# One column of nearly each block of router rows taken from the SBUF table instead of gathered from HBM

## The chip, the cores and the metric

The kernel runs on one core of a Trainium2 chip. The metric is the time of one execution on the device in microseconds, the median of several runs. All shapes and the graph come from the inputs below; the kernel is written by hand in Bass, with one instruction stream per engine and semaphores between them.

## What is computed

The reference, cut to what matters. A graph layer with 200,000 edges adds sums of transformed rows to x. The second part routes each of 6250 rows to two of four experts; its scores come from an attention over 131,072 random edges and the self loops.

```python
x = x + segment_sum((layernorm(x) @ W.T + b)[dst], src)          # 6250 nodes, 200,000 edges sorted by dst
z = layernorm(x)
h = (z @ W_gat).reshape(M, 4, 4)                                  # heads x experts
src = concat([edge_index[0], loops]); dst = concat([edge_index[1], loops])   # 131,072 edges
a_src = (h * att_src).sum(-1); a_dst = (h * att_dst).sum(-1)
e = leaky_relu(a_src[src] + a_dst[dst], 0.2)
ee = exp(e - segment_max(e, dst)[dst])
alpha = ee / (segment_sum(ee, dst)[dst] + 1e-16)
agg = segment_sum(h[src] * alpha[:, :, None], dst) + b_gat
scores = layernorm(agg).reshape(..., 4, 4).mean(1)
w = softmax(top_k(scores, 2))
for ei in range(4):
    g = where(topk_i == ei, w, 0).sum(-1)
    out = out + g * (gelu(z @ W1[ei] + b1[ei]) @ W2[ei] + b2[ei])
return x + out
```

## The kernel before

The first 2188 us sort the edges of both graphs, gather 1564 tiles of rows for the graph layer and sum them with one-hot matmuls. Then DVE writes `table`, [128, 50, 24] in f32: for each of 50*128 nodes the 16 values of h, a_src and a_dst. Node n*128+p stands in partition p at place n. SP stores the table to HBM as `tab_d`.

From there two things run side by side until about 3537 us.

The router. The edges, sorted by target, lie in 1073 columns of 128 edges. A column is one indirect DMA of GpSimd (line 707) that fetches 128 rows of 24 values from `tab_d` into `edge_ring`. The columns are grouped in 36 blocks of `GW` = 30 (the last has 23); the ring has three parts, one for each of GG = 3 blocks of a round, and there are NCH = 12 rounds. `gather_block` waits until the part's indices lie ready (`slot_ready`) and the block of the round before has been stored (`block_stored`). `router_block` on DVE waits for the last gather of its block (`gat_in`, lines 1597 to 1598), scans along the columns, hands exponents to ScalarE (`block_expo`), waits for the Exp (`block_exp`, line 1616), scans the sums and releases SP's store of the block (`block_summed`, line 598).

The experts. A chunk of four tiles of 128 rows is one round; `expert_chunk` exists on TensorE and on ScalarE. For each of four experts TensorE computes the up matmuls of four parts f into banks 0 and 1 (line 1084), ScalarE applies Gelu (line 893), TensorE computes the down matmuls of the four tiles into banks 2 and 3 (lines 1093 and 1094), ScalarE copies the output (line 898), and SP stores it. After the outputs of experts 0, 1 and 2 ScalarE does the Exp of the router's block 0, 1 or 2 of the round (line 902), and only then goes on to the next expert. All queues run in the order in which they are written.

After the last block GpSimd gathers 49 columns of sums (line 724), DVE computes the gates, and TensorE and DVE weigh the outputs of the experts.

`ps` is the whole PSUM, `big` one large SBUF tensor that holds the nodes and the areas of sorts and router, `gathered`, `mid` and `late` are reused areas; `late` holds `table`, and the expert inputs `xc`.

## Time and profile before

| | us |
|---|---|
| median of 3 runs | 3685.77 (3684.28 to 3686.68) |
| profiled execution | 3684.18 |
| its span, first to last instruction | 3682.4 |
| first phase, until the first router gather | 2188 |
| router gathers, first to last start | 2187.9 to 3535.1 |
| from the last gather's start to the end | 147 |
| TensorE, DVE, ScalarE, GpSimd busy | 2496.6, 2058.2, 1424.8, 2636.3 |

The mean granted clock of TensorE was 0.847 of its full speed. In the profile a row of a group names line, engine, operation, output and inputs, and says how long the engine was busy in it and how long it stood idle ahead of it, with what ended the wait. "issue" is time in which an engine waited for nothing that the profile shows. The share of busy time says little here: GpSimd is busy for 72% of the span, and the rest of its time in the router's stretch is the gap between two of its DMAs.

### The profile page before, as it was taken

Reading aid. Unit: us, or ns where it says so; the run is one execution under the profiler, and the core shown is the slowest. Engines: PE = TensorE matmul, PEld = TensorE weight load, DVE = VectorE, ACT = ScalarE, POOL = GpSimd, SP = SyncE. Lnnn points to the kernel's source line nnn. Section 1 sums busy time; section 2 is a strip of 40 time slices with the busy share of each in tenths; the row PEclk is TensorE's granted clock in tenths of the full one; section 3 lists DMA queues with packets and bytes.
Section 4 is the critical chain, followed back from the end, with each engine's and each line's share of the span. In section 5 each row is a group of like instructions: output and inputs, shape, how many; then the busy total and the mean of one; then the engine's idle time right before and its main releaser. Section 6 shows DMA issues by size and latency. Waiting matters only on the chain.

```text
span 3682.4 us, 50262 instructions
## 1 busy us (share of the span) xinstructions
PE 2496.6 (68%) x8581; PEld 1541.0 (42%) x8581; DVE 2058.2 (56%) x5644; ACT 1424.8 (39%) x4241; POOL 2636.3 (72%) x2760
## 2 busy tenths in 40 slices
PE   3777767776767766667666668776557676576746
PEld 2444444454444444444444445443334333343425
DVE  8868788877776777777767653323222222323246
ACT  4357666654444444444444313222122221222214
POOL 3467777777777777777777767777777777777761
PEclk8878999888888888888888868998888888898978
DMA  5134444444444444444444442222212222222236
GB/s 160 45 105 116 116 115 114 115 110 115 116 116 116 116 115 116 116 116 116 115 115 115 125 121 74 50 47 41 45 35 45 46 45 41 40 45 41 50 127 251
DMA packets 183449, 346.81 MB, mean 94 GB/s; under 512 B 50076, under 2 KB 115813, under 8 KB 183248
## 3 DMA queue, kind: packets, MB, share of 16 engines
q0 software_dynamic: 111008, 238.19, 26.9%
q1 hardware_dynamic: 70976, 105.23, 8.0%
q8 instruction: 78, 1.28, 0.1%
q14 instruction: 123, 1.01, 0.1%
q10 hardware_dynamic: 1264, 1.11, 0.1%
HBM read 284.17 MB, written 60.17 MB: 94 GB/s over the span
## 4 chain that ended last, share of the span: by engine, by line
POOL 39%; DMA 23%; issue 18%; DVE 7%; PE 7%; SPq 4%; ACT 1%; DVEq 0%; POOLq 0%; ACTq 0%
POOL big L707 28%; DMA gathered<-h_d,big 22%; POOL gathered L692 10%; PE ps L1046 4%; SPq L540 4%; POOL big L724 1%; DVE big L1469 1%; PE ps L967 1%; ACT junk L768 1%; DVE big L1158 1%; DVE big L1159 1%; DVE big L1198 1%; PE ps L989 0%; DVE big L1188 0%; DVE big L1742 0%
## 5 line engine op out<-in xcount | busy, mean ns | idle before, releaser
L692 POOL DMA_INDIRECT gathered<-h_d,big x1564 | 1485.3, 950 | 493.3 <-issue 279.4
L1046 PE MATMUL ps<-gathered,mid 128*128 x3512 | 1275.5, 499 | 572.3 <-SPq L537 336.5
L707 POOL DMA_INDIRECT big<-tab_d,big x1073 | 1021.4, 952 | 327.0 <-issue 327.0
L1046 PEld LDWEIGHTS ps<-gathered,mid 128*128 128x128 f32 x3512 | 723.5, 228 | 942.2 <-issue 813.1
L1084 PE MATMUL ps<-late,weights 128*128 128x512 f32 (+1 forms) x832 | 411.0, 645 | 390.2 <-ACT gathered L893 383.4
L1469 DVE TENSOR_TENSOR big<-big,ps 128x280 f32 x878 | 387.7, 442 | 373.0 <-PE ps L1046 357.8
L757 ACT ACTIVATE ps<-big 128x576 f32<-128x576 f32 (+3 forms) x342 | 222.2, 650 | 668.7 <-DVEq L1509 606.4
L1598 DVE COPY big<-flags 128x30 int32 x33 | 6.4, 192 | 797.0 <-DMA big<-tab_d,big 797.0
L1446 DVE SCALAR_TENSOR_TENSOR mid<-ps,big,step_rows 128x256 f32<-128x256 f32 x878 | 415.1, 473 | 37.9 <-DVE big L1159 22.8
L1084 PEld LDWEIGHTS ps<-late,weights 128*128 128x128 f32 x832 | 166.9, 216 | 610.5 <-ACT gathered L893 413.8
L1093 PE MATMUL ps<-weights,gathered 128*128 128x256 f32 x1568 | 391.1, 392 | 39.1 <-ACT gathered L893 39.1
L849 ACT ACTIVATE oh_lo<-digit_axis,big 128x128 bf16<-128x128 f32 x1024 | 395.4, 386 | 0.0
L848 ACT ACTIVATE oh_hi<-digit_axis,big 128x64 bf16<-128x64 f32 x1024 | 341.1, 333 | 31.9 <-PE ps L1052 31.8
L1093 PEld LDWEIGHTS ps<-weights,gathered 128*128 128x128 f32 x1568 | 282.3, 190 | 158.2 <-ACT gathered L893 80.3
L1455 DVE BATCH_NORM_STATS2 big<-big x580 | 247.8, 427 | 103.4 <-DVE big L1159 32.0
L1158 DVE TENSOR_TENSOR big<-big,ps 128x576 f32<-128x576 f32 (+3 forms) x342 | 249.8, 730 | 12.7 <-ACT ps L757 12.0
L1159 DVE TENSOR_TENSOR big<-big,ps 128x576 f32<-128x576 f32 (+3 forms) x342 | 249.6, 730 | 0.0
L898 ACT ACTIVATE mid<-ps 128x1024 f32<-128x1024 f32 (+1 forms) x52 | 50.6, 974 | 510.0 <-PE ps L1094 510.0
L893 ACT ACTIVATE gathered<-ps,b1s 128x512 f32<-128x512 f32 (+1 forms) x208 | 133.9, 661 | 196.5 <-PE ps L1084 195.6
L843 ACT ACTIVATE step_rows<-big 128x2 f32 x878 | 165.3, 190 | 68.6 <-DVE mid L1446 43.5
L1052 PE MATMUL ps<-oh_hi,oh_lo 128*128 128x64 bf16 x1024 | 171.5, 205 | 0.0
L1052 PEld LDWEIGHTS ps<-oh_hi,oh_lo 128*128 128x128 bf16 x1024 | 112.2, 110 | 93.3 <-issue 11.9
(307 smaller groups left out, 1935.6 us busy)
## 6 DMA issues: line engine op xcount, KB each, us to landing
gathered<-h_d,big POOLq DMA_INDIRECT x1564, 2.8
y_d<-mid SPq DMA_DIRECT2D x48, 512.0 KB, 2.8
big<-tab_d,big POOLq DMA_INDIRECT x1073, 2.4
sums_d<-big SPq DMA_DIRECT2D x35, 360.0 KB, 2.3
weights<-y_d SPq DMA_DIRECT2D x12, 1024.0 KB, 9.5
h_d<-gathered SPq DMA_DIRECT2D x25, 280.0 KB, 2.2
xT_d<-gathered SPq DMA_DIRECT2D x25, 256.0 KB
big<-in_x SPq DMA_DIRECT2D x3, 2048.0 KB, 10.2
```

Source lines behind the costliest of these rows:

```text
L692: nc.gpsimd.indirect_dma_start(gathered[:, n % RING, t, :], None, h_d[:, :], bass.IndirectOffsetOnAxis(ap=tile_cols[c][:, at:at + 1], axis ...
L707: nc.gpsimd.indirect_dma_start(edge_ring[:, g, q, :], None, tab_d[:, :], bass.IndirectOffsetOnAxis(ap=gat_slot[:, g, q:q + 1], axis=0)).th ...
L848: nc.scalar.activation(oh_hi[:, q % HQ, :], digit_axis[:, 0:64], ACT.Sign, bias=dig_hi[:, q:q + 1])
L849: nc.scalar.activation(oh_lo[:, q % HQ, :], digit_axis[:, :], ACT.Sign, bias=dig_lo[:, q:q + 1]).then_inc(digit_ready, 1)
L1046: last = nc.tensor.matmul(ps_step[k % PRING], onehot[:, k % RING, t, :], flat[:, bass.ds(slot + t * DX, DX)], start=(t == 0), stop=(t == W ...
L1052: nc.tensor.matmul(ps_hist, oh_lo[:, q % HQ, :], oh_hi[:, q % HQ, :], start=False, stop=False).then_inc(digit_done, 1)
L1084: last = nc.tensor.matmul(bank(f % 2)[:, 0:T], w1s[:, e, k, f * P:(f + 1) * P], xc[:, 0:tiles, k * P:(k + 1) * P], start=(k == 0), stop=(k ...
L1093: nc.tensor.matmul(y, hidden[:, e % 2, f, n * P:(n + 1) * P], w2s[:, e, f, :], start=(f == 0), stop=False)
L1158: V.tensor_tensor(tlo, lo, hi, ALU.min)
L1159: last = V.tensor_tensor(thi, lo, hi, ALU.max)
L1446: V.scalar_tensor_tensor(out=onehot[:, k % RING, :, :], in0=ps_iota.unsqueeze(1).to_broadcast([P, WIN, P]), scalar=block_base[:, k:k + 1], ...
L1469: V.tensor_tensor(nodes[:, bass.ds(col, DX)], nodes[:, bass.ds(col, DX)], ps_step[k % PRING], ALU.add).then_inc(step_added, 1)
```

## The change

For 34 of the 36 blocks (all but the first and the last) GpSimd gathers 29 columns, and the last column of the block is picked out of `table` on the chip. A node's index was split when the indices were made: `low_of` keeps its lower seven bits (the partition in the table), `high_of` the place from 0 to 49. The steps, in time order for the pick of block k+1, while block k is worked on:

- DVE, at the start of block k: `low_hot` = (column number == low_of), [128 edges, 128].
- TensorE, in expert e after the up matmuls: turns it by a matmul with the identity into bank 7; ScalarE copies it to `low_hot_t`.
- TensorE, after the second tile's down matmuls: three matmuls `low_hot_t` by the flat table, 1200 columns (512, 512, 176), into banks 4 to 6: for each edge the 50 rows of its partition.
- DVE, between the exponents of block k and the wait for its Exp (`choose`): masks the 50 places with (place == high_of), reading PSUM, and sums them up into `picked_rows`, [128, 24].
- DVE, at the start of block k+1, after the comparison for k+2: copies the picked rows into the ring.

`scratch` lays the masked products over the areas that the sort used (`oh_hi`, `oh_lo`, `junk`); `step_iota` and `stats` are reused in the same way. The loops lose a round at an end where that round differs (DVE's first; TensorE's first and last; ScalarE's last).

```diff
@@ constants, tensors
+    PICKS = 1
+    PREPS = GG * NCH - 2
...
+        scratch = sb("scratch", [P, 64 * HQ // 2 + P * HQ // 2 + (RAW_W[1] + 1) // 2])
+        products = scratch[:, 0:NBP * ROW].rearrange("p (n f) -> p n f", f=ROW)
+        picked_rows = scratch[:, NBP * ROW:NBP * ROW + PICKS * ROW].rearrange("p (m f) -> p m f", f=ROW)
...
+        low_hot = step_iota[:, 0:PICKS * P].rearrange("p (m c) -> p m c", m=PICKS)
+        low_hot_t = step_iota[:, PICKS * P:2 * PICKS * P].rearrange("p (m c) -> p m c", m=PICKS)
...
+        ps_pick = ps[:, 4 * 512:4 * 512 + NBP * ROW]
@@ GpSimd
             for g in range(GG):
-                gather_block(0, g, GW, True)
+                gather_block(0, g, GW - PICKS if g else GW, True)
             with pool.Fori(1, NCH - 1) as i:
                 for g in range(GG):
-                    gather_block(i, g, GW, False)
+                    gather_block(i, g, GW - PICKS, False)
             for g in range(GG):
-                gather_block(NCH - 1, g, block_width(NCH - 1, g), False)
+                gather_block(NCH - 1, g, GW - PICKS if g < GG - 1 else LAST_W, False)
@@ ScalarE, expert_chunk
+                    if e in picks:
+                        act.wait_ge(low_turned, (i - 1) * GG + e + 1)
+                        nc.scalar.activation(low_hot_t, bank(7)[:, 0:PICKS * P].rearrange("p (m c) -> p m c", m=PICKS),
+                                             ACT.Copy).then_inc(low_copied, 1)
                     act.wait_ge(down_done, i * EXP + e + 1)
@@ TensorE
+            def pick(j, m):
+                pe.wait_ge(rows_chosen, j * PICKS + m + 1)
+                flat_table = table.rearrange("p n f -> p (n f)")
+                for a in range(0, NBP * ROW, 512):
+                    b = min(a + 512, NBP * ROW)
+                    last = nc.tensor.matmul(ps_pick[:, a:b], low_hot_t[:, m, :], flat_table[:, a:b], start=True, stop=True)
+                last.then_inc(rows_picked, 1)
...
+                    j = (i - 1) * GG + e
+                    if e in picks:
+                        pe.wait_ge(low_ready, j + 1)
+                        for m in range(PICKS):
+                            last = nc.tensor.transpose(bank(7)[:, m * P:(m + 1) * P], low_hot[:, m, :], ident[:, :])
+                        last.then_inc(low_turned, 1)
                     pe.wait_ge(act_done, (i * EXP + e + 1) * FC)
...
-                    last.then_inc(down_done, 1)
+                        if n == tiles - 1:
+                            last.then_inc(down_done, 1)
+                        if n == 1 and e in picks:
+                            pe.wait_ge(low_copied, j + 1)
+                            pick(j, 0)
@@ DVE, indices (first phase)
+                    if low.shape[1] > 1:
+                        for where, index in ((low_of, low), (high_of, at)):
+                            done(V.tensor_copy(where.rearrange("p (b m) -> p b m", m=PICKS), listed(index)))
@@ DVE, router_block
+            def choose(j, m):
+                at = j * PICKS + m
+                dve.wait_ge(rows_picked, at + 1)
+                dve.wait_ge(rows_chosen, at + 1)
+                V.scalar_tensor_tensor(out=products, in0=iota_c[:, 0:NBP].unsqueeze(2).to_broadcast([P, NBP, ROW]),
+                                       scalar=high_of[:, bass.ds((j + 1) * PICKS + m, 1)],
+                                       in1=ps_pick.rearrange("p (n f) -> p n f", f=ROW),
+                                       op0=ALU.is_equal, op1=ALU.mult).then_inc(rows_masked, 1)
+                dve.wait_ge(rows_masked, at + 1)
+                V.tensor_reduce(picked_rows[:, m, :], products.rearrange("p n f -> p f n"), axis=AX.X, op=ALU.add).then_inc(rows_chosen, 1)
...
-                dve.wait_ge(gat_in[g], i * (16 * GW) + 16 * width)
+                if prepares:
+                    for m in range(PICKS):
+                        last = V.tensor_scalar(low_hot[:, m, :], iota_c[:, :], low_of[:, bass.ds((k + 1) * PICKS + m, 1)], None, ALU.is_equal)
+                    last.then_inc(low_ready, 1)
+                if picked:
+                    for m in range(1, PICKS):
+                        choose(k - 1, m)
+                dve.wait_ge(gat_in[g], i * (16 * (GW - PICKS)) + 16 * (width - PICKS if picked and g else width))
+                if picked:
+                    dve.wait_ge(rows_chosen, k * PICKS + 1)
+                    V.tensor_copy(rows[:, GW - PICKS:GW, :], picked_rows)
...
+                if prepares:
+                    choose(k, 0)
                 dve.wait_ge(block_exp, k + 1)
```

What stands on GpSimd between the row of the table's first use and the last gathers, before; the loop from `UNCONDITIONAL_BRANCH` on runs 10 times, L707 is the gather:

```order
L698 DMA big<-tab_d,head_i 128x24
L707 DMA big<-tab_d,big 128x24 x90
L713 UNCONDITIONAL_BRANCH
L713 ISA
L704 REGISTER_ALU
L707 DMA big<-tab_d,big 128x24 x30
L702 REGISTER_ALU
L707 DMA big<-tab_d,big 128x24 x30
L702 REGISTER_ALU
L707 DMA big<-tab_d,big 128x24 x30
L713 REGISTER_ALU
L713 COMPARE_AND_BRANCH
L707 DMA big<-tab_d,big 128x24 x83
```

The same place on GpSimd now (the gather is L722):

```order
L713 DMA big<-tab_d,head_i 128x24
L722 DMA big<-tab_d,big 128x24 x88
L728 UNCONDITIONAL_BRANCH
L728 ISA
L719 REGISTER_ALU
L722 DMA big<-tab_d,big 128x24 x29
L717 REGISTER_ALU
L722 DMA big<-tab_d,big 128x24 x29
L717 REGISTER_ALU
L722 DMA big<-tab_d,big 128x24 x29
L728 REGISTER_ALU
L728 COMPARE_AND_BRANCH
L722 DMA big<-tab_d,big 128x24 x81
```

Each block has one gather fewer, the first and the last excepted; nothing else on this engine moved.

DVE in the first block, from the difference of the maxima (`exps`) on, before:

```order
L1614 TENSOR_TENSOR big<-big 128x30x4 [waits block_steps]
L1615 TENSOR_TENSOR big<-big 128x30x4
L1616 REGISTER_ALU
L1617 COPY big<-big 128x30x4 [waits block_exp]
L1618 COPY big<-big 128x4
L1620 TENSOR_TENSOR big<-big 128x30x4 x4
```

DVE at that place now, up to the start of the next block:

```order
L1681 TENSOR_TENSOR big<-big 128x30x4 [waits block_steps]
L1682 TENSOR_TENSOR big<-big 128x30x4
L1632 SCALAR_TENSOR_TENSOR scratch<-iota_c,stats,ps 128x1200 [waits rows_chosen,rows_picked]
L1637 TENSOR_REDUCE scratch<-scratch 128x24 [waits rows_masked]
L1686 COPY big<-big 128x30x4 [waits block_exp]
L1687 COPY big<-big 128x4
L1689 TENSOR_TENSOR big<-big 128x30x4 x4
L1691 COPY big<-big 128x30x4
L1693 SCALAR_TENSOR_TENSOR big<-big 128x120
L1697 SCALAR_TENSOR_TENSOR big<-big 128x30 [waits block_steps]
L1697 SCALAR_TENSOR_TENSOR big<-big 128x30 x19
L1699 COPY big<-big 128x20 [waits block_steps]
```

The multiply and the reduction of the pick stand ahead of the wait for the Exp.

TensorE in an expert of a full chunk, from the last up matmuls (L1084) to the down matmuls of the four tiles (L1093, L1094), before:

```order
L1084 MATMUL ps<-late,weights 128x512 [waits act_done]
L1084 MATMUL ps<-late,weights 128x512
L1087 ISA
L1093 MATMUL ps<-weights,gathered 128x256 [waits y_copied,act_done]
L1093 MATMUL ps<-weights,gathered 128x256 x3
L1094 MATMUL ps<-b2s,ones 128x256
L1093 MATMUL ps<-weights,gathered 128x256 x4
L1094 MATMUL ps<-b2s,ones 128x256
L1093 MATMUL ps<-weights,gathered 128x256 x4
```

TensorE at that place now, in expert 0 of the first full chunk:

```order
L1112 MATMUL ps<-late,weights 128x512 [waits act_done]
L1112 MATMUL ps<-late,weights 128x512
L1122 MATMUL ps<-ident,step_iota 128x128 [waits low_ready]
L1130 MATMUL ps<-weights,gathered 128x256 [waits y_copied,act_done]
L1130 MATMUL ps<-weights,gathered 128x256 x3
L1131 MATMUL ps<-b2s,ones 128x256
L1130 MATMUL ps<-weights,gathered 128x256 x4
L1131 MATMUL ps<-b2s,ones 128x256
L1101 MATMUL ps<-late,step_iota 128x512 [waits rows_chosen,low_copied]
L1101 MATMUL ps<-late,step_iota 128x512
L1101 MATMUL ps<-late,step_iota 128x176
L1130 MATMUL ps<-weights,gathered 128x256 x4
```

The turn with its wait for DVE stands ahead of the down matmuls, and the pick between the second and the third tile.

## Rows read from the trace of the kernel before

**Rows 1.** The page's chain that ended last, shares by line, first row.

```profile
POOL big L707 28%; DMA gathered<-h_d,big 22%; POOL gathered L692 10%; PE ps L1046 4%; SPq L540 4%; POOL big L724 1%; DVE big L1469 1%; PE ps L967 1%; ACT junk L768 1%; DVE big L1158 1%; DVE big L1159 1%; DVE big L1198 1%; PE ps L989 0%; DVE big L1188 0%; DVE big L1742 0%
```

**Rows 2.** Line 707: durations, GpSimd's idle time ahead, who waited for it (us, times).

```profile
L707 POOL DMA_INDIRECT big<-tab_d,big x1073: 940/944/1374, 2187.9 to 3535.1; - x179
...
  issue: 327.0, 1073
...
  DVE big L1598: 797.0, 32
```

**Rows 3.** Line 902, the Exp on ScalarE: what it waited for.

```profile
  DVE big L1615: 338.6, 22
```

**Rows 4.** Timeline of DVE: start, us, line, operation; three single instructions.

```profile
2182.03 1.41 DVE L1523 TENSOR_TENSOR late<-big,rstd 128x1200 f32<-128x1200 f32 x1
...
2223.58 0.28 DVE L1569 TENSOR_SCALAR big<-iota_c,head_node 128x128 f32<-128x128 f32 x1
...
3634.20 1.05 DVE L1719 TENSOR_REDUCE big<-big 128x132 f32<-128x528 f32 x1
```

**Rows 5.** Timeline near 3566 us: GpSimd, DVE, TensorE.

```profile
3566.26 2.13 POOL L724 DMA_INDIRECT big<-sums_d,end_idx  x1 [0.30 <-issue]
...
3566.08 1.50 DVE L1660 SCALAR_TENSOR_TENSOR big<-iota_c,head_node,big 128x1225 f32<-128x1225 f32 x1
...
3567.63 4.45 PE L1111 MATMUL ps<-big 128*128 128x500 f32 x6 [2.05 <-DVE big L1660]
```

**Rows 6.** Timeline near 2220 us: DVE and GpSimd.

```profile
2220.50 1.26 DVE L1562 TENSOR_REDUCE small<-flags 128x1 f32<-128x1073 f32 x1
2220.63 0.94 POOL L707 DMA_INDIRECT big<-tab_d,big  x1 [0.30 <-issue]
```

**Rows 7.** Timeline of DVE, one block: first step, after the Exp, last.

```profile
2642.08 0.18 DVE L1598 COPY big<-flags 128x30 int32 x1 [27.29 <-DMA big<-tab_d,big]
...
2646.78 0.22 DVE L1617 COPY big<-big 128x120 f32<-128x120 f32 x1 [0.47 <-ACT big L902]
...
2652.41 0.18 DVE L1630 COPY big<-big 128x20 f32<-128x20 f32 x1
```

**Rows 8.** Timeline of GpSimd within the same block.

```profile
2648.38 0.94 POOL L707 DMA_INDIRECT big<-tab_d,big  x1 [0.30 <-issue]
2649.63 1.17 POOL L707 DMA_INDIRECT big<-tab_d,big  x1 [0.30 <-issue]
2651.11 0.94 POOL L707 DMA_INDIRECT big<-tab_d,big  x1 [0.30 <-issue]
```

**Rows 9.** The page's costliest groups: gathers and DVE in the first phase.

```profile
L692 POOL DMA_INDIRECT gathered<-h_d,big x1564 | 1485.3, 950 | 493.3 <-issue 279.4
...
L1469 DVE TENSOR_TENSOR big<-big,ps 128x280 f32 x878 | 387.7, 442 | 373.0 <-PE ps L1046 357.8
...
L1446 DVE SCALAR_TENSOR_TENSOR mid<-ps,big,step_rows 128x256 f32<-128x256 f32 x878 | 415.1, 473 | 37.9 <-DVE big L1159 22.8
...
L1158 DVE TENSOR_TENSOR big<-big,ps 128x576 f32<-128x576 f32 (+3 forms) x342 | 249.8, 730 | 12.7 <-ACT ps L757 12.0
```

**Rows 10.** Timeline of ScalarE (Exps) and TensorE in the first two rounds.

```profile
2271.66 0.40 ACT L902 ACTIVATE big<-big 128x240 f32<-128x240 f32 x1
...
2291.23 0.40 ACT L902 ACTIVATE big<-big 128x240 f32<-128x240 f32 x1
...
2348.64 0.40 ACT L902 ACTIVATE big<-big 128x240 f32<-128x240 f32 x1
...
2269.13 3.70 PE L1084 MATMUL ps<-late,weights 128*128 128x512 f32 x8
...
2278.60 2.00 PE L1093 MATMUL ps<-weights,gathered 128*128 128x256 f32 x8 [0.78 <-ACT gathered L893]
```

**Rows 11.** Timeline of SP and GpSimd; the page's DMA issues (KB, us to landing).

```profile
2278.05 0.34 SPq L598 DMA_DIRECT2D sums_d<-big  x1
...
2301.02 0.94 POOL L707 DMA_INDIRECT big<-tab_d,big  x1 [0.30 <-issue]
...
sums_d<-big SPq DMA_DIRECT2D x35, 360.0 KB, 2.3
```

**Rows 12.** Busy time by stretch: PE, PEld, DVE, ACT, POOL; granted clock, DMA.

```profile
2410.00:3536.00 1126.00, 744.01 (x2240) 409.50 (x2240) 290.29 (x1408) 236.62 (x290) 852.93 (x897) 0.85 0.21 43
```

More of the change, by code:

```diff
@@ L254, in gnn_ffn_kernel @@
         zero_bf = sb("zero_bf", [P, P], BF16)
-        oh_hi = sb("oh_hi", [P, HQ, 64], BF16)
-        oh_lo = sb("oh_lo", [P, HQ, P], BF16)
         digit_axis = sb("digit_axis", [P, P])
@@ L281, in gnn_ffn_kernel @@
         stats = sb("stats", [P, NBP, 6])
+        pick_at = stats[:, :, :].rearrange("p n s -> p (n s)")
+        LISTED = GG * NCH - 1
+        low_of = pick_at[:, 0:LISTED * PICKS]
+        high_of = pick_at[:, LISTED * PICKS:2 * LISTED * PICKS]
+        listed = lambda a: a[:, 0:LISTED * GW].rearrange("p (b q) -> p b q", q=GW)[:, :, GW - PICKS:GW]
         mv = sb("mv", [P, NBP, 2])
@@ L351, in gnn_ffn_kernel @@
         gat_in = [s(f"gat_in{g}") for g in range(GG)]
+        low_ready, low_turned, low_copied = s("low_ready"), s("low_turned"), s("low_copied")
+        rows_picked, rows_masked, rows_chosen = s("rows_picked"), s("rows_masked"), s("rows_chosen")
         xc_in, up_done, act_done, down_done, y_copied = (s("xc_in"), s("up_done"), s("act_done"),
@@ L649, in _ @@
                            allow_small_or_imprecise_dtypes=True).then_inc(consts, 1)
-            nc.gpsimd.iota(step_iota[:, :], [[1, C_STEPS[1]]], base=0, channel_multiplier=0,
+            nc.gpsimd.iota(step_iota[:, 0:C_STEPS[1]], [[1, C_STEPS[1]]], base=0, channel_multiplier=0,
                            allow_small_or_imprecise_dtypes=True).then_inc(consts, 1)
@@ L885, in _, with expert_chunk @@
             copy_xT2(UNITS - 1, 0, False)
-            def expert_chunk(i, tiles, first, blocks):
+            def expert_chunk(i, tiles, first, blocks, picks=()):
                 for e in range(EXP):
@@ L904, in _ @@
             expert_chunk(0, REST, True, False)
-            with act.Fori(1, NCH + 1) as i:
-                expert_chunk(i, CHT, False, True)
+            with act.Fori(1, NCH) as i:
+                expert_chunk(i, CHT, False, True, range(GG))
+            expert_chunk(NCH, CHT, False, True, range(1))
             act.wait_ge(run_expo, 1)
@@ L1074, in _, with expert_chunk @@
             turn_x(UNITS - 1, 0, xn2_ready, xn2_turned, False, xT2_ready)
-            def expert_chunk(i, tiles, first):
+            def pick(j, m):
[5 more added lines that the diff above has]
+                last.then_inc(rows_picked, 1)
+            def expert_chunk(i, tiles, first, picks=(), rest=()):
                 T = tiles * P
@@ L1086, in expert_chunk @@
                         last.then_inc(up_done, 1)
+                        if f == 1 and e in rest:
+                            for m in range(1, PICKS):
+                                pick((i - 1) * GG + e - 1, m)
+                    j = (i - 1) * GG + e
[4 more added lines that the diff above has]
+                        last.then_inc(low_turned, 1)
                     pe.wait_ge(act_done, (i * EXP + e + 1) * FC)
@@ L1094, in expert_chunk @@
                         last = nc.tensor.matmul(y, ones[0:1, :], b2s[0:1, e, :], start=False, stop=True)
-                    last.then_inc(down_done, 1)
+                        if n == tiles - 1:
[3 more added lines that the diff above has]
+                            pick(j, 0)
             expert_chunk(0, REST, True)
-            with pe.Fori(1, NCH + 1) as i:
-                expert_chunk(i, CHT, False)
+            expert_chunk(1, CHT, False, range(GG), range(1, GG))
+            with pe.Fori(2, NCH) as i:
+                expert_chunk(i, CHT, False, range(GG), range(GG))
+            expert_chunk(NCH, CHT, False, range(1), range(2))
             pe.wait_ge(tails_ready, 1)
@@ L1581, in _, with router_block @@
             done(last)
-            def router_block(i, g, more, width=GW):
+            def choose(j, m):
[8 more added lines that the diff above has]
+                V.tensor_reduce(picked_rows[:, m, :], products.rearrange("p n f -> p f n"), axis=AX.X, op=ALU.add).then_inc(rows_chosen, 1)
+            def router_block(i, g, more, width=GW, picked=True, prepares=True):
                 k = i * GG + g
@@ L1595, in router_block @@
                 rows = edge_ring[:, g, 0:width, :]
-                dve.wait_ge(gat_in[g], i * (16 * GW) + 16 * width)
+                if prepares:
[3 more added lines that the diff above has]
+                if picked:
+                    for m in range(1, PICKS):
+                        choose(k - 1, m)
[3 more added lines that the diff above has]
+                    V.tensor_copy(rows[:, GW - PICKS:GW, :], picked_rows)
                 if more:
@@ L1633, in _ @@
             dve.wait_ge(table_stored, 16)
-            with dve.Fori(0, NCH - 1) as i:
+            dve.sem_inc(rows_chosen, 1)
+            for g in range(GG):
+                router_block(0, g, True, GW, g > 0)
+            with dve.Fori(1, NCH - 1) as i:
                 for g in range(GG):
@@ L1638, in _ @@
             for g in range(GG):
-                router_block(NCH - 1, g, False, block_width(NCH - 1, g))
+                router_block(NCH - 1, g, False, block_width(NCH - 1, g), g < GG - 1, g == 0)
             dve.wait_ge(block_summed, GG * NCH)
```

6 lines of the change are left out of this document (4 added, 2 removed).

## Prediction

> **What bounds the kernel now.** I read the page's totals first, then the group of the router gathers, then GpSimd's waits, then a stretch of each engine. The chain that ended last gives 28% of the span to the gathers of line 707 [rows 1], which run from 2187.9 to 3535.1 us. Behind these 1073 DMAs the only entry is "issue", 327.0 us in 1073 gaps, never over 0.3 us: GpSimd waits for no engine and no transfer there [rows 2]. One gather costs its median 0.944 us plus the gap 327.0/1073 = 0.305, so 1.249 us; over the whole stretch (3535.1-2187.9)/1072 = 1.257, since some are longer. The others wait for it: DVE stands 797.0 us ahead of 32 of its blocks for a gather to land [rows 2], some 27 us of each 30*1.257 = 37.7, and ScalarE stands 338.6 us for DVE ahead of the Exp of line 902 [rows 3]. The router's gathers set the time of the stretch, and each one that goes is worth its pitch, unless the work that replaces it slows GpSimd or becomes the new pace.
>
> **The part removed.** The count falls in 34 blocks (number 1 to number 34 of 0 to 35) by one: 90+10*90+83 = 1073 becomes 88+10*87+81 = 1039. 34 * 1.249 = 42.5 us; by the mean pitch it would be 42.7. The longer gathers hang on DVE's own steps, whose number stays, so I take 42.5. Nothing is late next behind it: the first gather waits for the table as before, and the last block has neither a pick nor a preparation, so what stands between the last gather and the end moves as a whole.
>
> **DVE's additions.** A block now has a comparison 128x128, a masking multiply over 1200 elements from PSUM, a reduction to 24, and a copy of 24. The comparison has its twin at line 1569, 0.28 us; the multiply lies between 1.41 us (line 1523, 1200 elements) and 1.50 (line 1660, 1225); the reduction is at least 1.3 us (1.26 for 1073 elements in a row), and where it strides, 1.05 us for 528 elements would make 2.4 for 1200 [rows 4, 5, 6]. With the copy 0.2 that is 3.2 to 4.4 us a block. The Exp on ScalarE runs beside it (DVE stands 0.47 us for it now), so a block takes DVE some 3 to 4 us longer: 14 of 36.4 instead of 10.5 (2642.08 to 2652.59) of 37.7 [rows 7]. It is hidden by the 27 us in which DVE waits for gathers; if that cover were gone, it would cost 34 * 3.5 = 119 us.
>
> **What DVE's additions do to GpSimd.** This is the unknown that matters. Gathers are longer at times, and the trace shows when: the one at 3566.26 took 2.13 instead of 0.94 us while DVE ran line 1660 until 3567.58. It ended 0.81 us after that, so it had got 0.13 us far and then stood still [rows 5]. That instruction multiplies two inputs that both lie in SBUF. At 2649.63 one took 1.17 between two of 0.94, while DVE scanned in line 1628, also with both inputs in SBUF [rows 8]. Against that stand the two-input instructions of the first phase with one input in PSUM: line 1446 (415.1 us in all), line 1469 (387.7), line 1158 (249.8, 730 ns each) and its twin 1159. They fill some 1300 us of the first phase, and the 1564 gathers beside them mean 950 ns [rows 9], close to the 944 of an undisturbed one. The new multiply has the form of those: the scalar and iota_c in SBUF, the product in PSUM. The reduction of 1.26 us from 2220.50 on leaves the gather beside it at 0.94 [rows 6]. So I price multiply and reduction at nothing, with rows 5 as the other end. The comparison, SBUF to SBUF, can hold a gather for at most its 0.28 us: a gather is exposed at one moment in 1.25 us, so on average 0.28*0.28/(2*1.25) = 0.03 us, 1.1 us over 34; at the most 34*0.28 = 9.5.
> By the Trainium skill (SBUF — State Buffer, Who interferes with whom) a DVE instruction with at most one SBUF input outside the two-port modes never meets GpSimd, a reduction never does on this chip, and tensor_scalar in a two-port mode shuts GpSimd out of the shared ports for its whole length. The rows above agree on the first two; by the last the comparison would cost what I have put down, up to 9.5. The page also expects that two SBUF inputs hinder only a GpSimd instruction that reads SBUF and supposes that tensor_tensor leaves descriptors alone; the 2.13 us of line 1660 say that such an input does hinder a gather.
>
> **TensorE and ScalarE.** A block adds one turn 128x128 and three matmuls over 1200 columns, two passes each. Eight passes of 512 take 3.70 us [rows 10], so the three take 3.70/8*2*1200/512 = 2.2 us; line 1111, 1225 columns at its pace, needs from 3567.6 until about 3572.1, 4.5 us, as the upper end [rows 5]. With the turn and its copy, about 3 us. A new wait comes with it: behind the up matmuls of expert e TensorE waits for the comparison, which DVE makes only when it is through with the block before; queued behind are the down matmuls, and for them wait the output copy and the Exp of that block on ScalarE. At the start of the stretch the gathers are ahead, and the experts run unhindered: the first two Exps start at 2271.66 and 2291.23, 19.6 us apart, the third likewise, and the fourth, two experts on, at 2348.64, a round of 77 us [rows 10]. After the Exp of block 0 the next down matmuls start at 2278.60, 6.9 us later; DVE needs from the Exp on 0.4 and 5.8 us (2646.78 to 2652.59, [rows 7]) and the comparison 0.3, 6.5 in all; so I add 1 for that wait with the turn and its copy and 2 to 3 for the pick, and a round takes about 22.5+22.5+40.5 = 86 us. A round of GpSimd is 87*1.257 = 109 us. 23 us are left, no cost.
>
> **The buffers.** GpSimd may fill a part of the ring when the block three earlier is stored. The tightest place is the first: the store of block 0 starts at 2278.05 and lands 2.3 us later, block 3 begins with the 91st gather, at about 2301 [rows 11]. Two gathers fewer put it at 2298.5, the pick of block 0 puts the store at about 2281 and its landing at 2283.3. 15 us remain, and the later blocks have more, since a round of the experts is shorter than one of the gathers.
>
> **The first phase** gets two small casts on DVE, each waited for: 0.2 us each by the copy at 2642.08 [rows 7], at most 0.4 to 0.5 us where DVE is the last; nothing at the least. I take 0.4. Tables that moved within SBUF change no instruction.
>
> **The sum.** -42.5 + 1.1 + 0.4 = -41.0 us. The profiled execution took 3684.18 us (span 3682.4), which gives 3643.2; it lay 1.6 below the median of the runs, 3685.77, by which it would be 3644.8. Forecast: 3644.
>
> **Rivals.** (1) *Multiply holds GpSimd, reduction not.* If a stop of 1.4 us comes in each block, always one gather meets it, and waits 1.4 - 1.25/2 = 0.78 us on average; 34*0.78 = 26 of the 42.5 us go, and the time is about 3670. For it speaks line 1660, the only row of this length [rows 5]; against it all of rows 9.
> (2) *Both hold it: slower.* Multiply and reduction follow each other directly, together 2.8 us at the least. A gather would wait 2.8 - 0.62 = 2.2 us; 34*2.2 = 74, less the 41 saved, gives about 3717. The point from which this mechanism makes the kernel slower is a loss of 1.25 us a block. Against it speak rows 6 and 9 together.
> (3) *The chain of experts becomes the pace.* It would need over 109 us a round where I count 86. With TensorE at its lower level of 1.2 GHz throughout, its matmuls would double: at 18 us an expert and 3 us a pick 4*36+3*5+5 = 164 us a round, 12*(164-113) = +610, some 4295 us. The granted clock from 2410 to 3536 was 0.85 of full at TensorE 744 us busy of 1126 [rows 12], and the added matmuls leave less idle time than before, so little speaks for it.
> (4) *The saving does not come*, because some other step of the gathers paces them. The Pool rows show the fewer gathers, and rows 2 show no wait; if it were so, the time would be 3685.
>
> **How the numbers follow.** Forecast 0.86; rival 1 0.05; rival 2 0.04; rival 3 0.01; rival 4 with unforeseen losses in the first phase 0.02; a gain above 44 us 0.02. What can be told from no change is 0.2%, 7 us. Faster: 0.86+0.05+0.02 = 0.93; same 0.02; slower 0.05. The forecast's own range goes from 3684.2-42.7-1 = 3640.5 to 3644.8+9.5 = 3654 (comparison at its worst), and since it holds 0.86, it is also the range, with 0.5 more at each end: 3640 to 3655.
>
> **What would show it.** In the profile after: 1039 gathers, still all "issue", median 944, mean below 965; the first-to-last time of the gathers near 1306 us; the new multiply about 1.4 us and no gather of 1.5 us or more under it; DVE's wait for landed gathers down by the 3 to 4 us a block; ScalarE still waiting for DVE ahead of the Exp; from the last gather to the end 147 us as before. A mean gather above 970, a GpSimd wait other than "issue", or a longer first phase would make the prediction wrong, each by its own sum.

## The result and the profile after

The changed kernel takes 3637.38 us in the median of four runs (3635.91 to 3641.62), the kernel before 3685.03 on the same chip; the ratio is 0.9874, with a 95% interval of 0.9857 to 0.9891. That is 47.7 us, more than the 41 of the forecast, and the time lies 2.6 us below the stated range.

The answer to [rows 2], one line of the program and what it waits for: line 722 is now the gather of the router (duration in ns least/median/most, first and last start in us; then what GpSimd waited for and who waited for the gathers, us and times).

```profile
L722 POOL DMA_INDIRECT big<-tab_d,big x1039: 940/944/1329, 2191.9 to 3491.8; - x174
...
  issue: 316.7, 1039
...
  DVE big L1663: 647.2, 32
```

1039 gathers, all of them behind "issue" alone: GpSimd is still the pace, and nothing new waits in its way. The stretch from the first to the last of them fell from 1347.2 to 1299.9 us, by 47.3. From the last gather to the end it is 3639.6 - 3491.8 = 147.8 us, where it was 147.3. So the gain is in this stretch, and it is 4.8 us more than 34 pitches of 1.249. The groups of the stretch (busy us, mean ns | idle us), GpSimd and the pick's steps on DVE:

```profile
L722 POOL DMA_INDIRECT big<-tab_d,big x1039 | 984.5, 948 | 316.7 <-issue 316.7
...
L1637 DVE TENSOR_REDUCE scratch<-scratch 128x24 f32<-128x1200 f32 x34 | 103.2, 3035 | 1.2
L1632 DVE SCALAR_TENSOR_TENSOR scratch<-iota_c,stats,ps 128x1200 f32<-128x1200 f32 x34 | 49.5, 1456 | 52.2 <-PE ps L1101 52.2
L1655 DVE TENSOR_SCALAR step_iota<-iota_c,stats 128x128 f32<-128x128 f32 x34 | 10.7, 315 | 3.3 <-issue 3.1 <-DVE upper L1626 0.2
L1663 DVE COPY big<-scratch 128x24 f32<-128x24 f32 x34 | 6.3, 185 | 647.2 <-DMA big<-tab_d,big 647.2
```

A gather means 948 ns instead of 952. Against a floor of 0.944 us for each, GpSimd lost 1021.4 - 1073*0.944 = 8.5 us before, and 984.5 - 1039*0.944 = 3.7 after. The difference is the 4.8 us. DVE's wait for landed gathers fell from 797.0 to 647.2 us. Between 2400 and 3440 us, where the blocks follow each other evenly, it fell from 26.5 to 20.9 us a block, by 5.7. Of that 1.4 are the shorter block (37.7 us became 36.3), and 4.3 the added steps, which take 5.0 together and cover part of the wait for the Exp.

The first phase took 4 us longer in this trace (first gather at 2191.9, before 2187.9). This execution, 3641.62 us, is also the slowest of the four. The experiments below show first phases that differ by some microseconds with no change in them.

### The profile page after: what moved, and what is told of

Same layout as the page of the kernel before. It is cut to its first block, busy times and chain, and to the rows that moved or that the text cites. A ratio compares the mean times of both kernels' runs of the same rounds, so it can differ in the third digit from the quotient of the medians.

```text
span 3639.6 us, 50956 instructions
## 1 busy us (share of the span) xinstructions
PE 2587.8 (71%) x8819; PEld 1589.8 (44%) x8819; DVE 2218.4 (61%) x5782; ACT 1433.2 (39%) x4275; POOL 2596.7 (71%) x2726
## 4 chain that ended last, share of the span: by engine, by line
POOL 39%; DMA 23%; issue 18%; DVE 7%; PE 7%; SPq 4%; ACT 2%; DVEq 1%; POOLq 0%; ACTq 0%
POOL big L722 27%; DMA gathered<-h_d,big 23%; POOL gathered L707 10%; PE ps L1066 4%; SPq L555 4%; POOL big L739 1%; DVE big L1515 1%; ACT scratch L783 1%; PE ps L987 1%; DVE big L1201 1%; DVE big L1202 1%; DVE big L1241 1%; PE ps L1009 0%; DVE big L1814 0%; DVE big L1242 0%
## 5 line engine op out<-in xcount | busy, mean ns | idle before, releaser
L707 POOL DMA_INDIRECT gathered<-h_d,big x1564 | 1484.2, 949 | 496.8 <-issue 278.7
L722 POOL DMA_INDIRECT big<-tab_d,big x1039 | 984.5, 948 | 316.7 <-issue 316.7
L1663 DVE COPY big<-scratch 128x24 f32<-128x24 f32 x34 | 6.3, 185 | 647.2 <-DMA big<-tab_d,big 647.2
L864 ACT ACTIVATE scratch<-digit_axis,big 128x128 bf16<-128x128 f32 x1024 | 395.3, 386 | 0.0
L863 ACT ACTIVATE scratch<-digit_axis,big 128x64 bf16<-128x64 f32 x1024 | 340.9, 333 | 30.5 <-PE ps L1072 30.4
L1072 PE MATMUL ps<-scratch 128*128 128x64 bf16 x1024 | 172.0, 206 | 0.0
L1072 PEld LDWEIGHTS ps<-scratch 128*128 128x128 bf16 x1024 | 112.3, 110 | 95.2 <-issue 13.9
```

The source lines that it names most:

```text
L707: nc.gpsimd.indirect_dma_start(gathered[:, n % RING, t, :], None, h_d[:, :], bass.IndirectOffsetOnAxis(ap=tile_cols[c][:, at:at + 1], axis ...
L722: nc.gpsimd.indirect_dma_start(edge_ring[:, g, q, :], None, tab_d[:, :], bass.IndirectOffsetOnAxis(ap=gat_slot[:, g, q:q + 1], axis=0)).th ...
L863: nc.scalar.activation(oh_hi[:, q % HQ, :], digit_axis[:, 0:64], ACT.Sign, bias=dig_hi[:, q:q + 1])
L864: nc.scalar.activation(oh_lo[:, q % HQ, :], digit_axis[:, :], ACT.Sign, bias=dig_lo[:, q:q + 1]).then_inc(digit_ready, 1)
L1072: nc.tensor.matmul(ps_hist, oh_lo[:, q % HQ, :], oh_hi[:, q % HQ, :], start=False, stop=False).then_inc(digit_done, 1)
```

## The experiments

The question is where the 4.8 us beyond the removed pitches come from. Theory A: from the moments at which DVE's steps with two inputs in SBUF meet the gathers. Theory B: each removed gather is worth more than its pitch. Theory C: the surplus is outside the stretch. For every kernel the table has the gathers, the stretch from first to last start, the mean of one, the time lost above 0.944 us (busy time less that times the count), and the start of the first gather, all from its trace.

| kernel | gathers | stretch us | mean ns | lost us | first at |
|---|---|---|---|---|---|
| before | 1073 | 1347.2 | 952 | 8.5 | 2187.9 |
| after | 1039 | 1299.9 | 948 | 3.7 | 2191.9 |
| again | 1039 | 1299.4 | 947 | 3.2 | 2188.4 |
| all_gathers | 1073 | 1342.6 | 948 | 4.0 | 2188.0 |
| fewer_no_pick | 1039 | 1304.2 | 952 | 8.0 | 2189.9 |
| picks2 | 1005 | 1258.0 | 948 | 4.4 | 2192.4 |
| shift_a | 1073 | 1345.9 | 951 | 7.2 | 2190.4 |
| shift_b | 1073 | 1346.3 | 951 | 7.6 | 2190.2 |
| shift_c | 1073 | 1343.6 | 949 | 5.0 | 2188.0 |
| mask_sbuf | 1039 | 1326.4 | 973 | 30.1 | 2192.0 |

### again: the changed kernel once more

No edit.

> The changed kernel once more, for its own spread. Three theories stand. A: a gather left out is worth its regular pitch, 1.249 us, so 34 give 42.5; the rest of the 47.3 us by which the stretch of the gathers fell (1347.2 to 1299.9) is that fewer gathers meet a DVE step with two inputs in SBUF, because the pick shifts these steps against the gathers (time above 0.944 us a gather: 8.5 us before, 3.7 after). B: a gather left out is worth more than its pitch (47.3/34 = 1.39 us), for instance because each transfer less relieves the others. C: the surplus lies outside the stretch, in the first phase, by the moved areas in SBUF. Expected by A: stretch 1300 again within 1 us, since the meetings repeat from block to block; time 3637 to 3642. B the same. C: the first phase (until the first router gather) would be below the 2188 of before; the one trace so far has 2192, so C says this trace was an exception.

The median is 3635.15 us against 3685.16 (ratio 0.987, 0.9854 to 0.9887). The stretch is 1299.4, within 0.5 us of the first trace, while the first gather starts at 2188.4 instead of 2191.9. The saving in the stretch repeats, the 4 us of the first phase don't. `fewer_no_pick`, whose first phase is that of the kernel before, instruction for instruction, had its first gather at 2189.9 against 2187.9, and the three shift kernels, which share it too, at 2188.0 to 2190.4: the first phase varies by some microseconds with no change at all. The part behind the last gather varies as well, from 144.8 to 150.8 us over these kernels. That answers C: the surplus isn't there.

### all_gathers: the pick's steps, with nothing saved

```diff
-                gather_block(0, g, GW - PICKS if g else GW, True)
+                gather_block(0, g, GW, True)
...
-                    gather_block(i, g, GW - PICKS, False)
+                    gather_block(i, g, GW, False)
...
-                gather_block(NCH - 1, g, GW - PICKS if g < GG - 1 else LAST_W, False)
+                gather_block(NCH - 1, g, block_width(NCH - 1, g), False)
...
-                dve.wait_ge(gat_in[g], i * (16 * (GW - PICKS)) + 16 * (width - PICKS if picked and g else width))
+                dve.wait_ge(gat_in[g], i * (16 * GW) + 16 * width)
...
-                    V.tensor_copy(rows[:, GW - PICKS:GW, :], picked_rows)
```

> The changed kernel with all its pick steps, but all 1073 gathers made and the picked rows not copied into the ring (the output is the reference's). It shows the side effect of the steps alone. A: the stretch is 1347.2 less 4.8, so 1342 to 1343 us, mean gather near 948 ns, and the time 4 to 5 us below the kernel before. B: the stretch stays at 1347, time as before or slower. C: stretch 1347, the time below before by what the first phase gains.

```profile
L722 POOL DMA_INDIRECT big<-tab_d,big x1073 | 1016.9, 948 | 327.0 <-issue 327.0
```

This is the group of the gathers in the stretch. With more work on three engines and all gathers made, the stretch is 1342.6 us, 4.6 shorter than before. By the clock it is 3682.65 against 3685.16 (ratio 0.9994, 0.9985 to 1.0004), so the total doesn't tell it from no change, but the stretch does. Its lost time is 4.0 us, and that includes one gather alone that lost 0.67. The expectation A held; B's 1347 didn't.

### fewer_no_pick: the saving, without the pick

```diff
-                gather_block(0, g, GW, True)
+                gather_block(0, g, GW - 1 if g else GW, True)
...
-                    gather_block(i, g, GW, False)
+                    gather_block(i, g, GW - 1, False)
...
-                gather_block(NCH - 1, g, block_width(NCH - 1, g), False)
+                gather_block(NCH - 1, g, GW - 1 if g < GG - 1 else LAST_W, False)
...
-                dve.wait_ge(gat_in[g], i * (16 * GW) + 16 * width)
+                dve.wait_ge(gat_in[g], i * (16 * (GW - 1)) + 16 * (width - 1 if short and g else width))
```

Here `short` says that the block is neither the first nor the last.

> The kernel before with the last column of the same 34 blocks not gathered and nothing put in its place (the rows of that column are stale, so the output is not the reference's). It shows the saving alone. A: 34 times 1.249 off 1347.2, so 1304.7 us of stretch with the gathers as long as before (mean 952 ns); the time is 42.5 us below before and some 5 above the changed kernel. B: stretch 1300. C: stretch 1305, the difference to the changed kernel being in the first phase.

```profile
L707 POOL DMA_INDIRECT big<-tab_d,big x1039 | 988.8, 952 | 316.6 <-issue 316.6
```

1304.2 us, where A said 1304.7 and B 1300. The mean stays at 952 ns. So the two halves are apart: leaving the gathers out gives 43.0 us, which is 34 pitches, and the steps of the pick give 4.6. The median was 3644.44 (ratio 0.9888, 0.9872 to 0.9905), the changed kernel 3635.15 on the same chip; the 9 us between them are more than the stretch's 4.8. Between the two traces, 3643.35 and 3634.52 us, 4.8 lie in the stretch, 1.5 ahead of it and 2.7 behind it, and the last two are parts that vary from execution to execution.

### shift_a, shift_b and shift_c: other moments, nothing else

The kernel before, with one copy on DVE behind the wait for the Exp, N = 250, 540 and 104:

```diff
                 dve.wait_ge(block_exp, k + 1)
+                V.tensor_copy(oh_lo[:, :, :].rearrange("p q c -> p (q c)")[:, 0:N], ps[:, 4 * 512:4 * 512 + N])
```

> The kernel before with one copy of 250 elements from PSUM on DVE ahead of the steps that follow the Exp of a block (36 times); it serves no result. It moves the multiplies and scans of every block, which have both inputs in SBUF, some 0.3 us against the gathers. A (the surplus is a matter of when these steps meet a gather): the time above 0.944 us a gather in the stretch leaves the 8.5 us of before (the kernel with gathers left out had 8.0, the ones with pick steps 3.2 to 4.4) and goes to anything between 2 and 10; the stretch follows it, 1347.2 minus 8.5 plus the new value, although DVE has more work. A theory by which the pick steps help in themselves says 1347 unchanged.

> The same with 540 elements, some 0.6 us. A: again another value between 2 and 10, not the same as with 250; 1.25 us of shift would be a whole period of the gathers. Other theory: 1347.

The first two moved little: 7.2 and 7.6 us lost instead of 8.5, times of 3686.89 and 3689.03 (one run each, 3686.87 before). A's wide expectation held, but it would have been hard to miss. The traces, though, tell what the loss depends on. One block of three kernels, each with the gathers of GpSimd and the row of 20 scans on DVE (start, duration in us), first the kernel before:

```profile
2873.26 1.03 POOL L707 DMA_INDIRECT big<-tab_d,big  x1 [0.30 <-issue]
2874.60 0.94 POOL L707 DMA_INDIRECT big<-tab_d,big  x1 [0.30 <-issue]
2875.85 1.17 POOL L707 DMA_INDIRECT big<-tab_d,big  x1 [0.30 <-issue]
...
2874.42 4.17 DVE L1628 TENSOR_TENSOR_SCAN big<-big 128x30 f32<-128x30 f32 x20
```

The scans start 1.16 us after the start of a gather, and two gathers lose 0.09 and 0.23 us. In shift_a:

```profile
2875.80 1.02 POOL L707 DMA_INDIRECT big<-tab_d,big  x1 [0.30 <-issue]
2877.12 1.03 POOL L707 DMA_INDIRECT big<-tab_d,big  x1 [0.30 <-issue]
...
2876.03 4.13 DVE L1629 TENSOR_TENSOR_SCAN big<-big 128x30 f32<-128x30 f32 x20
```

0.23 us after the start, and the two gathers lose 0.08 and 0.09 us. In the changed kernel:

```profile
2821.93 0.94 POOL L722 DMA_INDIRECT big<-tab_d,big  x1 [0.30 <-issue]
2823.18 0.95 POOL L722 DMA_INDIRECT big<-tab_d,big  x1 [0.30 <-issue]
2824.43 0.95 POOL L722 DMA_INDIRECT big<-tab_d,big  x1 [0.30 <-issue]
...
2822.01 4.14 DVE L1697 TENSOR_TENSOR_SCAN big<-big 128x30 f32<-128x30 f32 x20
```

0.08 us after the start, and next to nothing is lost. Over all blocks the same offset goes with the same loss: 1.16 mostly with 0.31 us (17 of the 36 blocks of the kernel before start there, 13 of them lose that much and four 0.12), 0.21 to 0.26 with 0.16 (16 of 36 in shift_a), 0.08 with 0.01 (16 of 36 in the changed kernel, 20 in its second trace). DVE begins a block at the landing of a gather, so its steps keep a fixed distance from the pitch of the gathers, and the loss repeats from block to block. Why the offset matters is in the rows of the kernel before: three steps of one block, each with both inputs in SBUF, and the gather that each meets.

```profile
2644.55 0.94 POOL L707 DMA_INDIRECT big<-tab_d,big  x1 [0.30 <-issue]
2644.60 0.28 DVE L1610 SCALAR_TENSOR_TENSOR big<-big 128x120 f32<-128x120 f32 x1
2645.77 0.34 DVE L1614 TENSOR_TENSOR big<-big 128x120 f32<-128x120 f32 x1
2645.80 0.94 POOL L707 DMA_INDIRECT big<-tab_d,big  x1 [0.30 <-issue]
...
2646.99 0.86 DVE L1620 TENSOR_TENSOR big<-big 128x120 f32<-128x120 f32 x4
2647.05 1.03 POOL L707 DMA_INDIRECT big<-tab_d,big  x1 [0.30 <-issue]
```

The step of line 1610 starts 0.05 us after its gather, the one of line 1614 only 0.03 before it, and neither gather is longer; line 1614 itself takes 0.34 us instead of 0.28. Line 1620 starts 0.06 us before its gather, and the gather is held. What counts here is how long before the gather the step began: the 27 gathers of this trace that meet line 1614 in this way and the 27 that meet line 1610 lose nothing, and the 23 that start 0.05 to 0.07 us behind a step of line 1620 lose 0.08 us or more each.

From the offsets a shift of 0.17 us was chosen, a copy of 104 elements:

> The kernel before, all 1073 gathers, with a copy of 104 elements from PSUM behind each Exp. In the traces so far the time that a block's gathers lose follows from where DVE's row of 20 scans starts after the start of a gather: 0.07 to 0.08 us after it 0.01 us is lost, 0.23 after it 0.15, 1.16 after it 0.31, and 0.53 after it 0.06 or 0.46. The kernel before mostly starts at 1.16, the kernels with pick steps at 0.08, shift_a (its copy of 0.42 us moves the scans by 0.32) at 0.23, shift_b (0.72 us, moved by 0.62) at 0.53. A copy of 0.27 us moves 1.16 by 0.17 to 0.08. A: the time above 0.944 us falls from 8.5 to between 3 and 4.5, the stretch of the gathers from 1347.2 to about 1342.5, and the kernel is 4 to 5 us faster than before although nothing was taken out and DVE does more. If the pick steps helped in themselves, the stretch stays at 1346 or more.

The stretch of shift_c is 1343.6 us with 5.0 lost; the expectation was 1342.5 and 3 to 4.5. Its time is 3682.23 against 3685.68, ratio 0.999 with an interval of 0.998 to 0.9999: the kernel before gets some 3.5 us faster by an instruction that does nothing. The same block of it:

```profile
2872.68 0.94 POOL L707 DMA_INDIRECT big<-tab_d,big  x1 [0.30 <-issue]
2873.93 0.95 POOL L707 DMA_INDIRECT big<-tab_d,big  x1 [0.30 <-issue]
2875.18 0.95 POOL L707 DMA_INDIRECT big<-tab_d,big  x1 [0.31 <-issue]
...
2872.76 4.13 DVE L1629 TENSOR_TENSOR_SCAN big<-big 128x30 f32<-128x30 f32 x20
```

The scans now start 0.08 us after a gather. The 5.0 us lost are more than the 3 to 4.5 expected: only 12 of the 36 blocks sat at 0.08, 11 sat at 0.88 to 0.95 with 0.03 to 0.12 lost, and two at 0.01 lost 0.41 each.

### mask_sbuf: the price of the first rival

```diff
-                                       in1=ps_pick.rearrange("p (n f) -> p n f", f=ROW),
+                                       in1=table[:, :, :],
```

> The changed kernel with the masked multiply reading the 1200 values of the table in SBUF instead of the product in PSUM (the picked column holds wrong rows, so the output is not the reference's). It prices the first rival of the prediction: both inputs in SBUF for 1.45 us. If such a step holds a gather to its end, as line 1660 did (2.13 us), one gather in each of 34 blocks is longer by 0.2 to 1.45 us, 0.8 on average, 27 us in all, and the stretch is 1307 to 1348, most likely near 1327; gathers of 1.5 us and more appear. If only a GpSimd instruction that reads SBUF is hindered, and line 1660 was a chance, the stretch stays at 1300.

The stretch is 1326.4 us, 26.5 more than with the product in PSUM, 0.78 a block, and the one run took 3665.28. Timeline of GpSimd and DVE in one block:

```profile
2643.35 0.94 POOL L722 DMA_INDIRECT big<-tab_d,big  x1 [0.30 <-issue]
2644.60 1.46 POOL L722 DMA_INDIRECT big<-tab_d,big  x1 [0.30 <-issue]
2646.36 0.94 POOL L722 DMA_INDIRECT big<-tab_d,big  x1 [0.30 <-issue]
...
2643.78 1.46 DVE L1632 SCALAR_TENSOR_TENSOR scratch<-iota_c,stats,late 128x1200 f32<-128x1200 f32 x1
2645.27 3.03 DVE L1637 TENSOR_REDUCE scratch<-scratch 128x24 f32<-128x1200 f32 x1
```

The gather of 2644.60 ends at 2646.06, 0.82 us after the multiply's end at 2645.24; it had got 0.12 us far, as under line 1660 in [rows 5]. The gather under the reduction, at 2646.36, is untouched. The multiply does this in 29 of the 34 blocks, mostly for 0.51 us, and in the other five the loss under it is 0.06 to 0.19. But the gathers under the multiply lose 16.7 us together, where they lose 0.6 in the changed kernel, and that is only 16 of the 26.5 us. Another 9.4 lie behind the Exp, under lines 1689 to 1693, which the edit left alone (10.6 us instead of 1.2). In 12 blocks the held gather leaves the later ones where these steps hold one for some 0.6 us:

```profile
2610.99 0.86 DVE L1689 TENSOR_TENSOR big<-big 128x120 f32<-128x120 f32 x4
2611.42 1.57 POOL L722 DMA_INDIRECT big<-tab_d,big  x1 [0.30 <-issue]
...
2611.89 0.28 DVE L1693 SCALAR_TENSOR_TENSOR big<-big 128x120 f32<-128x120 f32 x1
```

This gather ends 0.82 us after line 1693. So the rule that the prediction drew from one row, that such a step holds a gather to the step's end, is borne out in most blocks, and the price of a held gather is not its own delay alone. The Trainium skill (SBUF — State Buffer, Who interferes with whom) has it that two inputs in SBUF hinder only a GpSimd instruction that reads SBUF and supposes, as an inference, that this leaves descriptors alone; these gathers read their indices from SBUF, and lose 26.5 us, so the measurement speaks against the inference and not against the rule.

### picks2 and picks3_turned: more of the same

picks2 is the changed kernel with `PICKS = 2`.

> The changed kernel with two columns of each of the 34 blocks picked instead of one (28 gathers). 1005 gathers. A: 42.5 us off the 1299.9, plus or minus 4 for other meetings, so a stretch of 1254 to 1261 and a time of about 3596. B: 1253 or less. The chain of experts would be the pace if its round passed 28*3*1.249 = 105 us; the unhindered round of the changed kernel was 21.6+21.7+39.8 = 83 us, and the second pick adds 2.3 us of matmuls, 0.3 of turn and up to 4.5 of DVE for each block, so 91 to 98: no wait of GpSimd other than issue is expected.

3597.88 us against 3685.16 (ratio 0.9767, 0.9751 to 0.9783): the fastest kernel of this study, 37 us below the changed kernel on the same chip. The stretch, 1258.0, is in A's window; 1005 gathers wait for nothing but issue. DVE stands only 267.6 us for a landed gather.

picks3_turned has `PICKS = 3` and the products laid out by feature:

```diff
-        products = scratch[:, 0:NBP * ROW].rearrange("p (n f) -> p n f", f=ROW)
+        products = scratch[:, 0:NBP * ROW].rearrange("p (f n) -> p n f", f=ROW)
```

> Three columns picked in each of the 34 blocks (27 gathers), and the masked products laid out by feature, so that the reduction reads 50 values in a row instead of one every 96 bytes. The reduction takes 3.04 us in the changed kernel; a read in a row took 1.26 for 1073, so 1.4 is expected. 971 gathers: the stretch is 1299.9 less 85 = 1215, plus or minus 4, and the time 3555, if GpSimd stays the pace. A round of the experts was 83.1 us with one pick and 86.0 with two, so about 92 against 27*3*1.249 = 101 of the gathers. If the experts or the waits among DVE and TensorE become the pace, GpSimd shows waits for block_stored and the time is above 3565.

3782.76 us, ratio 1.0257 (1.024 to 1.0274): slower than the kernel before. Waits of GpSimd (us, times, longest), the two rows that changed:

```profile
POOL big L722 <- DMA sums_d<-big: 145.3, 10, 17.3
...
POOL big L739 <- DMA sums_d<-big: 72.9, 1, 72.9
```

GpSimd now waits for stored blocks: the experts are the pace. Timeline of TensorE, the chain of picks:

```profile
2721.66 2.18 PE L1101 MATMUL ps<-late,step_iota 128*128 128x512 f32 x6
2727.88 4.37 PE L1101 MATMUL ps<-late,step_iota 128*128 128x512 f32 x6 [4.04 <-DVE scratch L1637]
2732.04 4.33 PE L1112 MATMUL ps<-late,weights 128*128 128x512 f32 x8
```

The third pick stands directly behind the second in TensorE's queue and waits 4.04 us, until DVE has masked and reduced the second, since there is one product area in PSUM; the up matmuls queue behind it. And DVE starts a block only when all its picks are in. The Exps come 50.9, 34.3 and 34.3 us after each other (2701.00, 2751.88, 2786.16, 2820.46), a round of 119.5 us, where I expected 92 and the gathers need 101. The layout did what it should to the reduction (1.40 us instead of 3.04), but the multiply, which then writes with a stride, went from 1.45 to 2.39. The step of this expectation that failed is the adding up of durations. The first two picks of a block take 2.28 and 2.18 us, as counted, but the third waits for DVE, and then takes 4.37 us in nearly every block: the granted clock over it is 0.50, the lower level of 1.2 GHz, after 4 us in which TensorE stood idle. How the 36 us by which the round is longer than that of one pick divide among the waits, the clock and the late starts of DVE was not tried. A placement that spreads the picks was not tried.

## Why the prediction was wrong

*What bounds the kernel* held: GpSimd's gathers, waited for by DVE, with nothing but issue between them, in both kernels.

*The part removed* is where it failed. 34 pitches of 1.249 us are right (fewer_no_pick shows 43.0 for the 42.5). The sentence that failed is "The longer gathers hang on DVE's own steps, whose number stays, so I take 42.5." The number stays, the moment doesn't. The 8.5 us were visible, as the difference between a mean of 952 and a median of 944 ns, and so was their cause. That the added steps come ahead of the two-input steps of each block, and that DVE keeps a fixed distance from the gathers, should have made them a term with bounds of its own: from all 8.5 us given back to some more lost. The measured value is -4.8. With that the low end would have been 3684.2 - 42.5 - 8.5 = 3633, and the range would have held the result. Of the 6.6 us between forecast and median, 4.8 are this term and 1.1 the price put on the comparison. The rows of before don't tell at which moment the changed steps would meet the gathers, so the direction was open; that the new offset is one of the good ones was luck.

*DVE's additions*: the multiply at 1.46 us is within its 1.41 to 1.50. The reduction took 3.04 us, over my 1.3 to 2.4: the row that I scaled, 1.05 us for 528 values summed to 132 (2.0 ns a value), reads with another stride and sums only four values an output; the new one takes 2.5 ns a value, and read in a row it takes 1.40 us in all. The step that failed there is the upper bound from a row of another layout; which property of the layout makes the difference was not tried. It cost nothing, as the cover was 27 us a block and is now some 21.

*What DVE's additions do to GpSimd*: the price of nothing for multiply and reduction held. 34 gathers began when the multiply had run for 0.06 us or more and had at least 0.15 to go, and none lost more than 0.003 us; under the reduction none took over 0.947. The 1.1 us for the comparison was not there to be found: no gather was long at it. That is no proof that it can't hold one, since in this trace it was never running 0.13 us after the start of a gather. The prediction's average took its moment for random, and DVE starts it at nearly fixed distances from a gather. Rival 1 was priced at 26 us, and mask_sbuf measured 26.5. That the two agree so well is partly luck: the rival counted one held gather a block, whose price came to 16 us, and the rest came from gathers that this pushed under later steps. Its condition, that an input in PSUM doesn't help, was the part that is false.

*TensorE and ScalarE*: a pick takes 2.28 us (2.2 expected), and the unhindered round is 21.6 + 21.7 + 39.8 = 83 us, 86 expected. The answer to [rows 10], ScalarE in the first round and a half:

```profile
2277.36 0.40 ACT L921 ACTIVATE big<-big 128x240 f32<-128x240 f32 x1
...
2298.95 0.40 ACT L921 ACTIVATE big<-big 128x240 f32<-128x240 f32 x1
...
2360.39 0.40 ACT L921 ACTIVATE big<-big 128x240 f32<-128x240 f32 x1
```

Rival 3 didn't come with one pick, and with three it did. The cause was not the one priced, the low clock throughout: over the stretch the granted clock was 0.89 there (0.85 before). TensorE's queue stood still for DVE, and after most of these waits the granted clock fell to the lower level for the pick behind them.

*The buffers*: the answer to [rows 11], SP and GpSimd:

```profile
2283.80 0.34 SPq L613 DMA_DIRECT2D sums_d<-big  x1
...
2302.24 0.98 POOL L722 DMA_INDIRECT big<-tab_d,big  x1 [0.30 <-issue]
```

Block 0 is stored some 16 us before its part of the ring is filled again, where I had 15.

*The first phase* got its two casts of 0.19 us. Against the 4 us by which executions differ there, they can't be seen. The rest of the miss is of this kind: the profiled execution of before, from which the sum starts, and the medians of the two kernels carry some of it: the kernel before has medians of 3685.03 to 3686.87 over the four sets of runs.

## What to carry to other kernels

When an engine's pitch is the bound, read its mean against its median: the difference is time that others take from it, and a change that moves their steps against a fixed pitch moves that term too, in either direction. Price it with both ends even if the change adds nothing to it. And before a saving is repeated, follow who waits for whom in the queues: the second pick a block gave another 37 us, where the first had given 50 on that chip, and the third lost everything, though each adds the same instructions.

## What the runs showed of the hardware that was not expected

- A gather by indirect DMA on GpSimd was held only by DVE instructions of which the first began before it did. A lone step with both inputs in SBUF that began at least 0.07 us before the gather and still ran 0.15 us after its start held it to the step's end in 47 of 60 meetings (the other 13 steps were scans), and 0.81 to 0.82 us more followed (2644.60 in mask_sbuf, 3566.26 in [rows 5]). One that began less than 0.04 us before the gather, or after it, held none: 688 such meetings in ten traces (picks3_turned left out), the longest delay 0.017 us. In them a step that began 0.02 to 0.04 us before the gather was itself longer, 0.34 us instead of 0.28 (line 1614 of the kernel before). Steps that follow each other without a gap can hold a gather together, as at 2611.42 in mask_sbuf.
- The instruction need not have two inputs. An integer `tensor_scalar` from SBUF to SBUF (line 1431 of the kernel before, 0.71 us from 2060.09) held the gather of 2060.34 to its end: 1.28 us instead of 0.94. The multiply with one input in PSUM held none, nor did the reductions from SBUF.
- A row of short scans holds it only sometimes: under the 20 scans of a block, 4.1 us without a pause, three or four gathers pass, and lose from nothing to 0.41 us together by where the row starts.
- On DVE a stride costs on either side: a reduction of 1200 f32 values to 24 took 3.04 us with a step of 96 bytes and 1.40 in a row; the multiply 1.45 us with a dense output and 2.39 with a step of 200 bytes.
